# Two more diagonal blocks cleared by GpSimd, keys and queries by halves, the attention's end in another order

## The edit

GpSimd clears tiles 9 and 11 as well, TensorE's masks for them and the table maskt_b go, and `values` waits for the two clears. On GpSimd the sum of x and bproj (xb) moves behind the low parts of the first stage (`lo_0`, `lo_1`), and the last wfc quarter behind the two powers. Keys and queries are computed by token halves, with the first half's keys begun once that half's input is there; one warming matmul goes, and VectorE makes its second selections after its input piece. At the attention's end ScalarE rounds the last wfc quarter before it copies raw1b, and TensorE transposes attn of the first half before the base1 sums, the second of which moves behind the first output.

```diff
--- before.py
+++ after.py
@@ -98,7 +98,6 @@
         ident = sb("ident", [P, P])
         ident_b = sb("ident_b", [P, P], BF16)
         mask_b = sb("mask_b", [P, P], BF16)
-        maskt_b = sb("maskt_b", [P, P], BF16)
         neg_half = sb("neg_half", [P, HALVES])
         zeros_b = sb("zeros_b", [P, P], BF16)
         scratch = sb("scratch", [P, 1])
@@ -219,15 +218,12 @@
                                pattern=[[-1, P]], channel_multiplier=1).then_inc(E("ident"), 1)
             pool.memset(neg_half[:, :], -0.5)
             pool.memset(ident_b[:, :], 0.0)
-            pool.memset(mask_b[:, :], 0.0)
-            pool.memset(maskt_b[:, :], 0.0).then_inc(E("cleared_consts"), 1)
+            pool.memset(mask_b[:, :], 0.0).then_inc(E("cleared_consts"), 1)
             pool.wait_ge(E("cleared_consts"), 2)
             pool.affine_select(out=ident_b[:, :], in_=ident_b[:, :], compare_op=ALU.not_equal, fill=1.0, base=0,
                                pattern=[[-1, P]], channel_multiplier=1)
             pool.affine_select(out=mask_b[:, :], in_=mask_b[:, :], compare_op=ALU.is_ge, fill=NEG, base=0,
-                               pattern=[[-1, P]], channel_multiplier=1)
-            pool.affine_select(out=maskt_b[:, :], in_=maskt_b[:, :], compare_op=ALU.is_ge, fill=NEG, base=0,
-                               pattern=[[1, P]], channel_multiplier=-1).then_inc(E("masks"), 1)
+                               pattern=[[-1, P]], channel_multiplier=1).then_inc(E("masks"), 1)
             for t in m:
                 pool.memset(t[:, :], 0.0)
             pool.memset(flat(vaug), 1.0).then_inc(E("attention_clear"), 1)
@@ -253,16 +249,13 @@
 
             wfc_low(0)
             wfc_low(1)
-            for t in (0, 1, 2, 3, 5, 7):
+            for t in (0, 1, 2, 3, 5, 7, 9, 11):
                 clear_later_keys(t)
             pool.wait_ge(E("y"), 1)
             pool.wait_ge(E("loaded_rows"), 16)
             pool.tensor_tensor(base1[:, :, :], y[:, :, :], row["bo"].unsqueeze(1).broadcast_to([P, HALVES, H]),
                                ALU.add).then_inc(E("base1"), 1)
             wfc_low(2)
-            pool.tensor_tensor(xb[:, :, :], x_in[:, :, :], row["bproj"].unsqueeze(1).broadcast_to([P, HALVES, H]),
-                               ALU.add).then_inc(E("xb"), 1)
-            wfc_low(3)
 
             def variance_power(n, i):
                 pool.wait_ge(E(f"mv_{i}"), n - 1)
@@ -276,6 +269,12 @@
 
             variance_power(2, 0)
             variance_power(2, 1)
+            wfc_low(3)
+
+            for i in range(HALVES):
+                pool.wait_ge(E(f"lo_{i}"), 1)
+            pool.tensor_tensor(xb[:, :, :], x_in[:, :, :], row["bproj"].unsqueeze(1).broadcast_to([P, HALVES, H]),
+                               ALU.add).then_inc(E("xb"), 1)
             pool.wait_ge(E("xb"), 1)
             pool.wait_ge(E("cur1"), HALVES)
             pool.tensor_tensor(base2[:, :, :], xb[:, :, :], cur1[:, :, :], ALU.add).then_inc(E("base2"), 1)
@@ -311,7 +310,7 @@
             act.wait_ge(E("T_0"), 1)
             for k in range(KT):
                 act.activation(in_full[:, k, tokens(0)], banks[1][:, tile(k)], ACT.Identity,
-                               scale=col["ln1_g"][:, k:k + 1], bias=col["ln1_b"][:, k:k + 1])
+                               scale=col["ln1_g"][:, k:k + 1], bias=col["ln1_b"][:, k:k + 1]).then_inc(E("in1_0"), 1)
             act.wait_ge(E("T_1"), 1)
             act.activation(in_full[:, 1, tokens(1)], banks[5][:, tile(0)], ACT.Identity,
                            scale=col["ln1_g"][:, 1:2], bias=col["ln1_b"][:, 1:2]).then_inc(E("in1_act"), 1)
@@ -368,9 +367,9 @@
             maxima(5, 4, 2, 1)
             exps(7)
             exps(8, 9, 10, 11)
+            round_fc(3)
             act.wait_ge(E("pv"), 3)
             act.activation(att_raw[1][:, 2 * P:], banks[7][:, 2 * P:], ACT.Copy).then_inc(E("raw1b"), 1)
-            round_fc(3)
             act.wait_ge(E("ts0"), 1)
             act.activation(ao[:, :, tokens(0)], blocks(banks[5][:, 0:H], KT), ACT.Copy).then_inc(E("ao0"), 1)
             act.wait_ge(E("ts1"), 1)
@@ -530,12 +529,12 @@
                 dve.wait_ge(E("rstd1"), i + 1)
                 dve.tensor_scalar(hn[:, i, :], x_in[:, i, :], mv1[:, i, 0:1], rstd1[:, 1, i:i + 1],
                                   ALU.subtract, ALU.mult).then_inc(E(f"hn_{i}"), 1)
-            for i in range(HALVES):
-                selections(i, *(((0, 2), (0, 1)), ((1,), (2,)))[i])
+            selections(0, (0, 2), (0, 1))
             dve.wait_ge(E("loaded_columns"), 16)
             dve.wait_ge(E("T_1"), 1)
             dve.tensor_scalar(in_full[:, 0, tokens(1)], banks[2][:, tile(0)], col["ln1_g"][:, 0:1], col["ln1_b"][:, 0:1],
                               ALU.mult, ALU.add).then_inc(E("in1_dve"), 1)
+            selections(1, (1,), (2,))
             dve.wait_ge(E("rstd0"), 1)
             for i in range(HALVES):
                 ins = dve.tensor_scalar(y[:, i, :], x_in[:, i, :], mv1[:, i, 0:1], rstd1[:, 0, i:i + 1],
@@ -822,19 +821,26 @@
             warm(0, 1)
             pe.wait_ge(E("hn_1"), 1)
             turn_apart(2, 5, hn[:, 1, :]).then_inc(E("T_1"), 1)
-            warm(0, 2)
+            warm(0, 1)
+
+            def keys(i):
+                return accumulate([(banks[3][0:VT.stop, tokens(i)], raw["wkv"][:, k, :], in_full[:, k, tokens(i)])
+                                   for k in range(KT)])
+
+            def query(r):
+                for i in range(HALVES):
+                    ins = accumulate([(banks[(4, 6)[r]][:, tokens(i)], raw["wq"][:, k, tile(r)], in_full[:, k, tokens(i)])
+                                      for k in range(KT)])
+                ins.then_inc(E("q"), 1)
+
 
             pe.wait_ge(E("loaded_wkv"), 16)
+            pe.wait_ge(E("in1_0"), KT)
+            keys(0)
             pe.wait_ge(E("in1_act"), 1)
             pe.wait_ge(E("in1_dve"), 1)
-            accumulate([(banks[3][0:VT.stop, 0:S], raw["wkv"][:, k, :], in_full[:, k, :]) for k in range(KT)])\
-                .then_inc(E("k"), 1)
+            keys(1).then_inc(E("k"), 1)
             pe.wait_ge(E("loaded_wq"), 16)
-
-            def query(r):
-                accumulate([(banks[(4, 6)[r]][:, 0:S], raw["wq"][:, k, tile(r)], in_full[:, k, :]) for k in range(KT)])\
-                    .then_inc(E("q"), 1)
-
             query(0)
             query(1)
             pe.wait_ge(E("sel"), 2)
@@ -872,16 +878,13 @@
                     ins = pe.transpose(banks[5][:, tile(j)], m[i][:, 32 * (p0 + j):32 * (p0 + j) + P], ident[:, :])
                 ins.then_inc(E("mt"), 1)
 
-            def shifted(t, masked=False):
+            def shifted(t):
 
                 i, s, kh = keys_of(t)
                 o = banks[ST[t % 3]][:, :].rearrange("p (q o t) -> p q o t", q=2, o=2)
                 for odd in range(2):
                     ins = pe.matmul(o[:, :, odd, :], kst[:, odd, tokens(kh)], qst[:, 2 * s:2 * s + 2, tokens(i)],
-                                    start=(odd == 0 or not masked), stop=not masked)
-                if masked:
-                    ins = pe.matmul(banks[ST[t % 3]][:, :], ident_b[:, :], maskt_b[:, :].unsqueeze(1).broadcast_to([P, 4, P]),
-                                    start=False, stop=True)
+                                    start=True, stop=True)
                 ins.then_inc(E("st"), 1)
 
             def values(t, b):
@@ -960,12 +963,12 @@
             pe.wait_ge(E("max"), 12)
             turn_maxima(1, 6, 2)
             pe.wait_ge(E("exp"), 7)
-            shifted(9, masked=True)
+            shifted(9)
             pe.wait_ge(E("m_dve"), 1)
             pe.wait_ge(E("exp"), 8)
             shifted(10)
             pe.wait_ge(E("exp"), 9)
-            shifted(11, masked=True)
+            shifted(11)
             pe.wait_ge(E("raw0"), 1)
             for j in range(4):
                 ins = pe.transpose(banks[4][:, tile(j)], att_raw[0][:, tile(j)], ident[:, :])
@@ -976,6 +979,8 @@
             ins.then_inc(E("pv"), 1)
             for t in range(8, 12):
                 pe.wait_ge(E("exp"), t + 1)
+                if t % 2:
+                    pe.wait_ge(E("cleared"), 7 + t // 10)
                 ins = values(t, 7)
             ins.then_inc(E("pv"), 1)
             def residual(b, src, i, first):
@@ -988,23 +993,23 @@
             for j in range(2):
                 ins = pe.transpose(banks[6][:, tile(j)], att_raw[1][:, tile(j)], ident[:, :])
             ins.then_inc(E("ta"), 1)
-            pe.wait_ge(E("base1"), 1)
-            residual(0, base1, 0, True)
+            pe.wait_ge(E("attn"), 1)
+            turn(5, attn[:, 0, :]).then_inc(E("ts0"), 1)
             pe.wait_ge(E("raw1b"), 1)
             for j in range(2, 4):
                 ins = pe.transpose(banks[2][:, tile(j)], att_raw[1][:, tile(j)], ident[:, :])
             ins.then_inc(E("ta"), 1)
-            pe.wait_ge(E("attn"), 1)
-            turn(5, attn[:, 0, :]).then_inc(E("ts0"), 1)
+            pe.wait_ge(E("base1"), 1)
```

(3 more changed lines are left out.)

## What the kernel has to compute

```python
x = L0_attn_a_hidden_states                       # 8 x 256 x 256, one 256 x 256 sequence a core
x = x + _L0_attn_a_ref(_layernorm(x), ...)        # 16 heads of 16, one shared key/value head, causal;
                                                  # then x@wo + res, layernorm, gelu(h@wfc)@wproj + res
x = x + _L0_ffn_ref(_layernorm(x), ...)           # weights rounded to float8_e4m3: silu(gate)*up, down
x = x + _L0_attn_b_ref(_layernorm(x), ...)        # one head of 256, not causal
x = x + _L0_ffn_ref(_layernorm(x), ...)           # the same feed-forward weights again

# inside _L0_attn_a_ref
scores = jnp.einsum('bshd,btd->bhst', q, k) * scale
scores = jnp.where(jnp.tril(jnp.ones((S, S), bool)), scores, jnp.finfo(scores.dtype).min)
attn = jnp.einsum('bhst,btd->bshd', jax.nn.softmax(scores, axis=-1), v).reshape(B, S, H)
```

## Where the time went without the edit

| what | value |
|---|---|
| median of 3 runs | 91.8 us (91.77 to 92.21) |
| the profiled execution | 91.9 us, span of its slowest core (core 5) 90.2 us, cores 88.0 to 90.2 us |
| PE, DVE, ACT, POOL busy in core 5 | 90%, 69%, 60%, 33% |
| granted TensorE clock | 1.0 on all cores |
| core 6 | span 90.1 us; its first matmul that reads wout starts at 33.0 us, and it does not wait for that load |
| core 5 | its first matmul that reads wout starts at 33.30 us, 2.08 us after the matmul before it |

### Profiler output for the unedited kernel

How to read it: one execution, slowest core, us unless ns; L and a number is a source line. 1 busy time by engine, 2 the same in 40 slices (tenths; PEclk the granted TensorE clock), 3 DMA queues, 4 the chain that set the end, 5 groups by cost and what they waited for, 6 DMA issues and landing times.

```text
span 90.2 us, 1599 instructions; the slowest of 8 cores (88.0 to 90.2 us)
## 1 busy us (share of the span) xinstructions
PE 80.9 (90%) x580; PEld 65.9 (73%) x580; DVE 62.1 (69%) x162; ACT 54.2 (60%) x115; POOL 30.1 (33%) x49
## 2 busy tenths in 40 slices
PE   5987999999999829899999999999999897699960
PEld 1324797778696527899888779999999672599940
DVE  5575469999544552999999656966955847566770
ACT  6342786899937604986999697675433580286400
POOL 5860008546697320293336440000370005000000
PEclk9999999999999999999999999999999999999999
DMA  1397999999999600007789260000000000000003
GB/s 25 99 150 159 278 242 236 271 279 247 320 268 260 217 24 0 0 0 174 197 215 223 70 169 5 0 0 0 0 0 7 0 0 0 4 0 0 0 4 116
DMA packets 6008, 9.61 MB, mean 107 GB/s; under 512 B 752, under 2 KB 4080, under 8 KB 6000
## 3 DMA queue, kind: packets, MB, share of 16 engines
q1 hardware_dynamic: 5136, 7.15, 30.1%
q0 software_dynamic: 864, 2.36, 10.6%
HBM read 6.88 MB, written 0.26 MB: 79 GB/s over the span
## 4 chain that ended last, share of the span: by engine, by line
PE 51%; SPq 22%; DMA 13%; DVE 6%; ACT 2%; issue 2%
PE bank L798 38%; SPq L192 22%; DMA wout_raw<-in_w_out_t 11%; PE bank L1114 3%; DMA x_in<-in_x 2%; PE bank L809 2%; PE bank L1186 2%; PE bank L1142 2%; PE bank L1134 2%; ACT in_hi L385 1%; DVE base L781 1%; DVE bnst L636 1%; DVE y L724 1%; PE bank L1083 1%; PE bank L982 1%
## 5 line engine op out<-in xcount | busy, mean ns | idle before, releaser
L236 POOL TENSOR_TENSOR rstd<-mv,neg_half 128x1 f32<-128x1 f32 x8 | 4.7, 587 | 22.8 <-DVE mv L638 22.8
L712 DVE SCALAR_TENSOR_TENSOR probs<-bank,columns,probs 128x256 f32<-128x256 f32 x12 | 5.8, 483 | 5.2 <-ACT probs L460 5.0
L460 ACT ACTIVATE probs<-bank,columns 128x256 f32<-128x256 f32 x12 | 5.7, 476 | 4.9 <-PE bank L798 4.6
L804 PE MATMUL bank<-zeros_b 128*128 128x512 bf16 x20 | 7.1, 489 | 1.1 <-DVE zeros_b L502 1.1
L245 POOL TENSOR_TENSOR wfc_lo<-wfc_raw,wfc_hi 128x512 fp32r<-128x512 f32 x4 | 5.1, 1278 | 8.2 <-ACT wfc_hi L341 8.2
L574 DVE TENSOR_REDUCE m<-bank 128x2 f32<-128x512 f32 (+1 forms) x12 | 7.5, 680 | 0.2
L798 PE MATMUL bank<-wproj_raw,probs 128*128 128x256 f32 x32 | 7.4, 379 | 0.0
L351 ACT ACTIVATE probs<-bank 128x512 f32<-128x512 f32 x12 | 6.7, 597 | 0.4 <-PE bank L880 0.2
L798 PEld LDWEIGHTS bank<-wproj_raw,probs 128*128 128x128 f32 x32 | 6.0, 190 | 0.8
L798 PE MATMUL bank<-in_hi,gate_8bit 128*128 128x256 f32 x24 | 5.0, 288 | 0.7 <-DVE in_hi L679 0.6
L880 PE MATMUL bank<-mid_lo,kst 128*128 128x256 f32 x24 | 5.5, 321 | 0.1
(11 more groups left out here) (225 smaller groups left out, 235.6 us busy)
## 6 DMA issues: line engine op xcount, KB each, us to landing
wfc_raw<-in_wfc SPq DMA_DIRECT2D x1, 1024.0 KB, 8.3
wproj_raw<-in_wproj SPq DMA_DIRECT2D x1, 1024.0 KB, 21.1
gate_raw<-in_gate_w SPq DMA_DIRECT2D x1, 768.0 KB, 14.2
up_raw<-in_up_w SPq DMA_DIRECT2D x1, 768.0 KB, 17.0
down_raw<-in_down_w SPq DMA_DIRECT2D x1, 768.0 KB, 22.5
gate_raw<-gate_lift POOLq DMA_DIRECT2D x2, 384.0 KB, 3.6
up_raw<-up_lift POOLq DMA_DIRECT2D x2, 384.0 KB, 4.0
down_raw<-down_lift POOLq DMA_DIRECT2D x2, 384.0 KB, 3.4
```

The source lines that it names most:

```text
L236: pool.tensor_tensor(dst, src, neg_half[:, 0:dst.shape[1]], ALU.pow).then_inc(E(ok), 1)
L460: act.activation(silu[:, t, :], banks[pairs[t % 3][0]][:, 0:S], ACT.Silu, scale=col["gate_scale"][:, t:t + 1]).then_inc(E("silu"), 1)
L712: dve.scalar_tensor_tensor(out=full[:, t, :], in0=banks[pairs[t % 3][1]][:, 0:S], scalar=col["up_scale"][:, t:t + 1], in1=silu[:, t, :], o ...
L804: pe.matmul(banks[b][:, :], zeros_b[:, :], zeros_b[:, :].unsqueeze(1).broadcast_to([P, 4, P]), start=True, stop=True)
```

## Measured

New time over old: 1.0077, so slower.

The changed kernel takes 92.51 us (median of 20 runs), the kernel before 91.88 us (20 runs beside them): a ratio of 1.0077, 95% interval 1.0054 to 1.0101. It is slower by 0.77%. The ratios in this text leave out runs in which the cores of a die showed a lower granted clock and a longer time, so they are not exactly the quotients of the medians beside them.

The account below looks back on a forecast made before the run. The slowest core was held by the wout load, then by 8-bit weight preparation and ScalarE's split; no gain there, and delay of 1.3 to 2.2 less 0.8 idle gave about +1.0 us: 92.7 us, 8 in 10 between 91.5 and 93.5.

Parts of the forecast that it names:

- Slower by about 1%: Whole kernel: 92.7 us predicted, 8 times in 10 between 91.5 and 93.5; slower by over 0.5% had chance 0.60.
- The delay of base2 and of the first gate DMA: GpSimd behind the low parts: base2 ends near 41.5 us instead of 39.6, first gate DMA issued 1.3 to 2.2 us later.
- the loss passes through ScalarE: After ScalarE's 0.8 us idle, 0.5 to 1.4 us of DMA delay pass through its last split into TensorE's start at 53.33.
- The gain ahead of the stage: Ahead of 33.26 us: fewer mask and warming matmuls, no TensorE gap; 0.3 to 0.6 us for cores reaching wout late.
- That the slowest core waits for wout: Before 33.3 us, core 5's TensorE waits for the last weight load, landing at 33.26 us; it gains nothing ahead of it.
- The strongest way to the other side: If GpSimd's sum runs in 1.28 us and the DMA lands sooner than 3.6, ScalarE's slack swallows the delay: 91.4 us.

## Afterwards

### Why the prediction was right in its size and sign, and wrong on the way

**Slower by about 1%: right.** 92.7 us was forecast for a kernel measured before at 91.8; the changed kernel took 92.51, 0.77% (0.54 to 1.01) more than the kernel before beside it.

**The main cause.** GpSimd's sum of x and bproj was moved behind the first block's low parts. There it runs beside VectorE's lift steps (the steps on gate_lift, up_lift and down_lift), and the second sum, base2, falls onto VectorE's next step, which takes 1.33 us instead of 0.41. From the last low part (the last in_lo of the first block) to the first matmul on gate_8bit every core takes 16.69 us instead of 15.77. Moved alone in the kernel before, this sum made that stage 16.7 us and the kernel 0.74% slower (0.29 to 1.18). Put back alone in the changed kernel, it made the stage 15.77 us again, and the kernel took 92.27 us against 92.21 (ratio 1.003, 0.9982 to 1.0079): no slower than the kernel before by more than the noise, and not faster either, with a stretch behind VectorE's last step that was about 0.3 us longer.

**The delay of base2 and of the first gate DMA: right.** The forecast was 1.3 to 2.2 us. The DMA went out 3.56 us behind the last low part instead of 1.99, so 1.57 later, and ScalarE, which had never waited for it, now waits 1.71 us in core 1.

**The step that failed: the loss passes through ScalarE.** The prediction subtracted ScalarE's 0.8 us of idle time from the DMA's delay and left 0.5 to 1.4 us, which were to reach TensorE through ScalarE's last split of the input. That sum by itself gives 1.57 - 0.8 = about 0.8 us, near the 0.92 measured (the 0.8 was core 5's; the eight cores had 0.50 to 0.85), but the path is another: the loss came through VectorE's queue. That queue had no idle time between the last low part and the normalised input of the next block, and the prediction, which named VectorE's work only as what stretches GpSimd's sum, left out what GpSimd's sum does to VectorE. With the first gate DMA issued as early as before, but base2 still beside the lift steps, ScalarE had 0.91 us idle ahead of its split and the stage was 17.44 us, 1.67 over 15.77, for a lift step 1.66 longer. ScalarE's way is real but second: with the sum back between the wfc quarters and the DMA held to 4.18 us behind the low part, the stage was 16.95 to 17.53 us with short lift steps. In the changed kernel ScalarE is idle for only 0.1 to 0.2 us ahead of its split on seven cores, and in core 6 not at all. So the two ways are almost equally long: with VectorE's step short and the DMA as late, an estimate from these idle times is that 0.7 to 0.8 of the 0.92 us would have stayed. That the size of the loss came out right by way of ScalarE is partly luck, because nothing in the prediction ties the two ways together.

**What the two engines contend for.** In these traces a GpSimd sum of two SBUF tensors and VectorE's subtractions and lift steps on SBUF take turns: in core 1 of the changed kernel base2 ends at 40.40 us and the lift step behind it at 40.62; where base2 started 0.06 us before VectorE's subtraction, base2 kept its 1.29 us and the subtraction took 2.05 instead of 0.95. The Trainium skill, page "SBUF — State Buffer", section "Who interferes with whom", says that VectorE and GpSimd have a pair of SBUF ports between them, which a VectorE instruction in a two-port mode needs and which is held for the whole instruction by whoever issues first while the other blocks. It says that a VectorE instruction with two SBUF inputs contends as well with a GpSimd instruction that reads SBUF. The traces agree in both orders: the one that starts first keeps its time.

**The gain ahead of the stage: right in size as far as it can be read.** 0.3 to 0.6 us was forecast for cores that do not wait for the last load. The stretch from the first matmul on k_hi to the last wo product shrank from 20.92 to 20.77 us, and that first matmul starts at 10.16 us in the median of the cores instead of 10.38; on the earliest core the last low part ends at 34.95 us instead of 35.33. With GpSimd's old order, all other parts of the change and one spare GpSimd wait, the kernel took 91.47 us against 91.97, ratio 0.9956 (0.9921 to 0.9990), so about 0.4 us reached the time there. In the changed kernel the times do not resolve it: a loss of 0.92 us less a gain of 0.4 would be 0.5 us, which is the lower end of the measured 0.50 to 0.93 us (0.54 to 1.01%), and the late sum alone, without the gain, cost as much as the whole change. Which of the other parts brings the gain was not tried.

**That the slowest core waits for wout: only sometimes.** The prediction gave the slowest core nothing of this gain, since in the profiled execution of before it waited for that load. In the profiled execution after, the slowest core did not wait for it, and two other cores did. Which core is last changes from run to run, so part of the gain can reach the time.

**The strongest way to the other side** had the sum run in 1.28 us and the DMA land sooner than 3.6 us. In core 1 of the changed kernel the sum took 1.94, and the DMA was ready 3.58 us after its issue at 40.35.

### What to carry to other kernels

A sum on GpSimd can take time from VectorE's queue where VectorE works from SBUF at that moment: count that as well as what the sum waits for. Look for an idle stretch of GpSimd where VectorE reads PSUM; moved into such a stretch, this sum took 1.27 us and the stage was 15.73 to 15.77 us. When one engine's result becomes late, list every queue that loses time in that stretch, with its own idle time: here VectorE lost 0.92 us with none in hand and ScalarE 1.57 with 0.8, and the two costs do not add, the larger remainder counts. Cut a trace into stretches between events that each core has: at full granted clock this stage repeated to 0.02 us from core to core, before and after, while the times of single runs scattered by as much as the effect. Have an estimate for the path as well as for the size: here the wrong path gave nearly the right number.

### What the runs showed of the hardware that was not expected

The end of a program can cost about 0.3 us more for reasons that lie outside its work. In the three kernels whose page shows three packets on q14 (of kind instruction) the stretch from VectorE's last step to the end of the span was 2.42 to 2.62 us on all cores; in the six kernels with four packets it was 2.09 to 2.38. The final wait on TensorE's queue was 0.5 against 0.2 us, while the store's own wait was 1.4 to 1.6 in both kinds. One wait more on GpSimd went with the switch in two pairs: from 2.49 to 2.62 us down to 2.10 to 2.30 with a spare, already satisfied wait in GpSimd's old order, and from 2.45 to 2.56 down to 2.11 to 2.21 with a wait for the second lifted piece behind base2, where the sum was put back. In the first pair the ratio to the kernel before went from 1.001 (0.9958 to 1.0062) to 0.9956 (0.9921 to 0.9990). The kernels of the first pair ran on different chips, those of the second on the same one. The packet is not left out but comes later. In every core's trace of both kinds one of these packets starts about 4 us before the end of the span; the kernels with the short end have another 12 us or more before the end and none behind it, those with the long end have another 0.6 to 1.0 us behind the last instruction. That the packets are the cause, through the fetching of the program's last instructions, is inferred from these nine traces and was not tried by itself.

A GpSimd sum was also stretched by VectorE: the sum of 128x512 took 1.27 to 1.29 us alone and 1.93 to 2.10 where VectorE's subtraction of two SBUF tensors was already running.
